# A mixture-of-experts layer: shared-expert work moved out of the item loop, first rows read earlier, last quads in halves

### What does this kernel compute?

```python
x = x + linear_attention(layernorm(x))        # 4096 tokens of 128, 16 heads
z = layernorm(x)
logits = z @ router_w.T                       # 16 experts
top_vals, top_idx = top_k(logits, 2)
gates = sigmoid(top_vals)
gate, up = split(z @ gate_up_w[e])            # for each chosen expert e, 128 -> 2 x 128
moe = sum over the two of gates * ((silu(gate) * up) @ down_w[e])
shared = (silu(z @ shared_gate_w.T) * (z @ shared_up_w.T)) @ shared_down_w.T   # 256 wide
out = x + moe + shared
```

### Which lines change?

Seven shared halves run before the items instead of six, nine after the loop instead of eight, and none in the loop. The halves use two SBUF buffers each for activation and product, and the last three early ones write their down products to banks of their own. The rows of the first three items are loaded when the tokens of quads 0 to 6 have landed, if those quads alone fill the item (a small count, `first_need`, says so); the others wait for quad 7 as well. GpSimd waits at every second block in the middle, where it waited at every fourth. The last two quads are read, summed and stored by halves. A few filler products (`hold`) are put between TensorE's steps of the table. `WHOLE` is 6, `FIRST` 3.

```diff
-AHEAD = 6
-PIECES = TURNS - 1
-AFTER = AHEAD + PIECES // 2
+AHEAD = 7
 WLEAD, YLEAD = 4, 5
 SPAN = 144
+WHOLE = 6
+FIRST = 3
+DONE_FIRST = 16
+DUE = {3: (0,), 2: (1,), 1: (2, 3)}
 PARTS = 3
 PAD_ROWS = 8
 YROW = D + 2
 T_ROW, T_EXP, T_Y = 0, 1, 2
-LAST = [b for b in range(BLOCKS) if b < 4 or b >= BLOCKS - 4 or (not 16 <= b < 52 and b % 2 == 1) or b % 4 == 3]
+LAST = [b for b in range(BLOCKS) if b < 4 or b >= BLOCKS - 4 or b % 2 == 1]
...
-        sh_s, sh_h = rq, eq
+        sh_s = [rq[:, :], rk[:, :, :].rearrange("p t c -> p (t c)")]
+        sh_h = [eq[:, :], ek[:, :, :].rearrange("p t c -> p (t c)")]
...
-        piece = (pKVN[:, 2, :], pKVN[:, 3, :])
         late = [(flat(pKVN[:, 2:4, :]), flat(pN[:, 0:2, :])), (pQ[:, :], flat(pN[:, 2:4, :]))]
         pSD = pAT[:, 0:2 * D]
+
+        def banks_of(i):
+
+            return early[i % 3] if i < AHEAD else late[i % 2]
+
+        def down_bank(i):
+
+            if AHEAD - 3 <= i < AHEAD:
+                return early[i % 3][0 if i % 3 == 0 else 1][:, 0:2 * D]
+            return banks_of(i)[0][:, 0:2 * D] if i == HALVES - 1 else pSD
...
-            def load(it, at, first):
+            def load(it, at):
                 for j in range(BODY):
-                    if j % 2 == 0 and not first:
+                    if j % 2 == 0:
 
                         sp.wait_ge(s_acc, it * BODY + (j + 2 - BODY))
                     sp.dma_start(XS[:, j, :], routed[bass.ds(at[j], P), :]).then_inc(xs[j], 16)
 
             sp.wait_ge(t_table, 2)
             at = rows(0)
+            sp.wait_ge(t_first, 4)
+            need = nc.values_load_multi_w_load_instructions(first_need[0:1, :], engines=(sp.engine,), min_val=1,
+                                                            max_val=2)[1]
             sp.wait_ge(t_pads, 16 * EXPERTS)
-            for s_ in scat:
-                sp.wait_ge(s_, 16 * QUAD * TOP_K * NQ // 2)
-            load(0, at, True)
+            for j in range(FIRST):
+                sp.wait_ge(rows_in, need[j])
+                sp.dma_start(XS[:, j, :], routed[bass.ds(at[j], P), :]).then_inc(xs[j], 16)
+            sp.wait_ge(rows_in, 1)
+            sp.wait_ge(scat_last, 16 * QUAD * TOP_K)
+            for j in range(FIRST, BODY):
+                sp.dma_start(XS[:, j, :], routed[bass.ds(at[j], P), :]).then_inc(xs[j], 16)
             with sp.Fori(1, TURNS) as it:
-                load(it, rows(it), False)
+                load(it, rows(it))
...
-            for q in range(NQ):
+            for q in range(WHOLE):
                 sp.dma_start(YL[:, q, :].rearrange("p (b f) -> p b f", b=SPQ), res_v[q]).then_inc(yl[q], 16)
+            for i in range(2 * WHOLE, HALVES):
+                sp.dma_start(YL[:, i // 2, (i % 2) * TOP_K * HALF:(i % 2 + 1) * TOP_K * HALF],
+                             res_v[i // 2, :, i % 2, :]).then_inc(yh[i], 16)
...
+                    if q == NQ - 1 and t == 2:
+
+                        pool.wait_ge(scat[0], 16 * QUAD * TOP_K * NQ // 2)
+                        pool.wait_ge(scat[1], 16 * QUAD * TOP_K * (NQ // 2 - 1))
+                        pool.sem_inc(rows_in, 1)
                     for k in range(TOP_K):
                         nc.gpsimd.indirect_dma_start(
                             routed, bass.IndirectOffsetOnAxis(ap=ROWS[:, q, t, k:k + 1], axis=0),
-                            Z[:, q, t, k, :], None).then_inc(scat[q % 2], 16)
+                            Z[:, q, t, k, :], None).then_inc(scat[q % 2] if q < NQ - 1 else scat_last, 16)
 
 
             pool.wait_ge(t_table, 2)
-            need = nc.values_load_multi_w_load_instructions(done[0:1, :], engines=(pool.engine,), min_val=1, max_val=ITEMS)[1]
+            need = []
+            for part in (done[0:1, 0:DONE_FIRST], done[0:1, DONE_FIRST:]):
+                need += nc.values_load_multi_w_load_instructions(part, engines=(pool.engine,), min_val=1, max_val=ITEMS)[1]
+            wait_apart(pool, scat_last, 16 * QUAD * TOP_K)
+            pool.sem_inc(rows_in, 1)
...
-            def shared(count, banks, width):
-                act.wait_ge(h_gu, count + 1)
-                wait(act, h_h, count)
-                nc.scalar.activation(sh_s[:, 0:2 * width], banks[0][:, 0:2 * width], ACT.Silu).then_inc(h_silu, 1)
+            def shared(i):
+
+                act.wait_ge(h_gu, i + 1)
+                wait(act, h_h, i - 1)
+                nc.scalar.activation(sh_s[i % 2], banks_of(i)[0], ACT.Silu).then_inc(h_silu, 1)
 
             for i in range(AHEAD):
-                shared(i, early[i % 3], HALF)
+                shared(i)
 
             def body(it, first):
                 for j in range(BODY):
                     n = it * BODY + j
-                    if not first and j == 5:
-                        shared(it + (AHEAD - 1), piece, P)
...
                 act.wait_ge(c_out, q + 1)
                 act.dma_start(out_v[q], quad(X1, q).rearrange("p (b f) -> p b f", b=SPQ)).then_inc(s_out, 16)
-            act.wait_ge(s_out, 16 * NQ)
+            for i in range(2 * WHOLE, HALVES):
+                act.wait_ge(c_out, i - WHOLE + 1)
+                act.dma_start(out_v[i // 2, :, i % 2, :], X1[:, i * HALF:(i + 1) * HALF]).then_inc(s_out, 16)
...
+            def shared_h(i):
+
+                dve.wait_ge(h_silu, i + 1)
+                wait(dve, h_d, i - 1)
+                nc.vector.tensor_tensor(sh_h[i % 2], banks_of(i)[1], sh_s[i % 2], ALU.mult).then_inc(h_h, 1)
+
+            def shared_add(i):
+                dve.wait_ge(h_d, i + 1)
+                x1 = X1[:, bass.ds(i * HALF, HALF)]
+                nc.vector.tensor_tensor(x1, down_bank(i), x1, ALU.add).then_inc(h_add, 1)
...
+            nc.vector.tensor_copy(first_all[:, :], pZ[0:1, 256:273]).then_inc(t_first, 1)
             nc.vector.tensor_copy(cnt_e[:, :], pZ[0:EXPERTS, 0:P]).then_inc(t_cnts, 1)
-            early_h(0)
+
+            dve.wait_ge(t_first, 1)
+            nc.vector.tensor_tensor(first_count[:, :], first_all[:, 0:1], first_all[:, EXPERTS:], ALU.subtract).then_inc(t_first, 1)
+            dve.wait_ge(t_first, 2)
+            nc.vector.tensor_scalar(first_late[:, :], CN[0:1, C_FIRST:C_FIRST + FIRST], first_count[:, :], None,
+                                    ALU.is_gt).then_inc(t_first, 1)
+            dve.wait_ge(t_first, 3)
+            nc.vector.tensor_scalar(first_need[:, :], first_late[:, :], 1.0, None,
+                                    ALU.add).then_inc(t_first, 1)
+            shared_h(0)
...
+            for i in range(3, AHEAD - 1):
+                shared_h(i)
+                if i < AHEAD - 2:
+                    shared_add(i - 1)
+            shared_h(AHEAD - 1)
+            for i in range(AHEAD - 3, AHEAD):
+                shared_add(i)
...
-                    if not first and j == 6:
-                        shared_h(it + (AHEAD - 1), piece, P)
-                    if not first and j == 9:
-                        shared_add(it + (AHEAD - 1), (it + (2 * AHEAD - 1)) * P, P)
...
+            def total_half(i):
+                dve.wait_ge(yh[i], 16)
+                dve.wait_ge(h_add, i + 1)
+                x1 = X1[:, i * HALF:(i + 1) * HALF].rearrange("p (t c) -> p t c", t=HALF // P)
+                y = y_of[:, i // 2, 2 * (i % 2):2 * (i % 2) + 2, :, :]
+                nc.vector.tensor_tensor(x1, x1, y[:, :, 0, :], ALU.add).then_inc(c_sum, 1)
+                dve.wait_ge(c_sum, i - WHOLE + 1)
+                nc.vector.tensor_tensor(x1, x1, y[:, :, 1, :], ALU.add).then_inc(c_out, 1)
+
+            for i in range(AHEAD, HALVES):
+                shared_h(i)
+                if i > AHEAD:
+                    shared_add(i - 1)
+                for q in DUE.get(HALVES - i, ()):
                     total(q)
-            shared_add(count_of(HALVES - 1), (HALVES - 1) * HALF, HALF)
-            for q in range(due(HALVES - 1 - AFTER), NQ):
-                total(q)
+            total(4)
+            total(5)
+            shared_add(HALVES - 1)
+            for i in range(2 * WHOLE, HALVES):
+                total_half(i)
...
+            def shared_gu(i, parts=range(4)):
+                if i >= AHEAD:
+                    wait(pe, h_h, i - 1)
+                else:
+                    wait(pe, h_h, i - 2)
+                for part in parts:
+                    f, w0, bank = part // 2, (F_SG, F_SU)[part % 2], banks_of(i)[part % 2]
+                    l = nc.tensor.matmul(bank[:, f * HALF:(f + 1) * HALF], WF[:, w0 + f * P:w0 + (f + 1) * P],
+                                         ZT[:, bass.ds(i * HALF, HALF)], start=True, stop=True)
...
+            def shared_d(i, free=0):
+                pe.wait_ge(h_h, i + 1)
+                wait(pe, h_add, i - free)
+                for t in range(HALF // P):
                     for f in range(2):
-                        l = nc.tensor.matmul(pSD[:, t * D:(t + 1) * D],
-                                             sh_h[:, f * width + t * P:f * width + (t + 1) * P],
```

(109 more changed lines are left out.)

### What did one profiled run look like?

The page is one execution under the profiler, slowest core; times in us unless marked ns, Lnnn a source line. Parts: engine busy times, 40 slices in busy tenths (PEclk is TensorE's granted clock), DMA queues, the critical chain, the costliest instruction groups (busy, mean ns, idle before and its releaser), DMA issues.

```text
span 318.3 us, 5357 instructions
## 1 busy us (share of the span) xinstructions
PE 241.5 (76%) x1340; PEld 194.3 (61%) x1341; DVE 163.2 (51%) x755; ACT 127.3 (40%) x343; POOL 122.9 (39%) x132
## 2 busy tenths in 40 slices
PE   6999966875858495929668897875987988479970
PEld 2577755654746383618457776763966777268960
DVE  5778955483637354334424453452344445142596
ACT  2878761466434230321125553452443435132210
POOL 0000173736454554647004454444345544733000
PEclk9999995869697869887989997997897979969995
DMA  8999820101010101114252332322323321102954
GB/s 254 417 221 251 300 89 19 54 21 53 25 42 25 45 27 42 33 36 126 79 127 66 83 92 72 87 68 58 75 75 84 91 61 55 49 25 80 395 188 165
DMA packets 26779, 33.07 MB, mean 104 GB/s; under 512 B 4467, under 2 KB 20982, under 8 KB 26630
## 3 DMA queue, kind: packets, MB, share of 16 engines
q1 hardware_dynamic: 20054, 21.69, 23.5%
q0 software_dynamic: 4096, 8.46, 8.0%
q10 hardware_dynamic: 2608, 2.68, 2.5%
HBM read 15.74 MB, written 12.75 MB: 89 GB/s over the span
## 4 chain that ended last, share of the span: by engine, by line
PE 67%; issue 15%; DVE 8%; ACT 4%; another core or an unknown queue 4%; DVEq 0%; ACTq 0%
PE pZ L1109 7%; PE pQ L1109 7%; PE pKVN L965 6%; PE pKV L925 5%; PE pKVN L1117 4%; PE pN L915 4%; PE pKVN L915 4%; PE pZ L904 3%; PE pN L1117 3%; PE pT L1103 3%; PE pN L1016 3%; PE pKV L955 2%; PE pN L981 2%; PE pN L1103 2%
## 5 line engine op out<-in xcount | busy, mean ns | idle before, releaser
L331 POOL DMA_INDIRECT routed<-ZB,ROWS x64 | 61.4, 959 | 90.1 <-DVE ROWS L639 73.0
L341 POOL DMA_INDIRECT results<-Y x64 | 61.2, 957 | 77.0 <-DVE Y L771 61.1
L1109 PE MATMUL pZ<-WF,attT 128*128 x80 | 28.8, 445 | 5.5 <-ACT attT L439 3.5
L766 DVE SCALAR_TENSOR_TENSOR Y<-pKVN,XS,Y 128x128 f32 x40 | 14.1, 351 | 36.7 <-PE pKVN L1117 12.0
L1109 PE MATMUL pQ<-WF,attT 128*128 x80 | 28.8, 444 | 3.7 <-ACT attT L439 3.3
L766 DVE SCALAR_TENSOR_TENSOR Y<-pN,XS,Y 128x128 f32 x40 | 14.0, 351 | 30.3 <-PE pN L1117 13.4
L439 ACT COPY attT<-pN 128x256 f32<-128x256 f32 (+1 forms) x41 | 15.1, 368 | 26.6 <-PE pT L1103 12.7
L439 ACT COPY attT<-pT 128x256 f32<-128x256 f32 (+1 forms) x42 | 15.2, 362 | 23.7 <-PE pN L1103 6.9
L925 PE MATMUL pKV<-WF,eq 128*128 128x128 f32 x128 | 19.1, 293 | 6.3 <-DVE X L782 6.3
L925 PEld LDWEIGHTS pKV<-WF,eq 128*128 128x128 f32 x128 | 17.5, 204 | 7.8 <-DVE eq L776 7.4
L965 PE MATMUL pKVN<-WA,XNT 128*128 128x256 f32 x64 | 21.9, 503 | 0.0
(11 more groups left out here) (161 smaller groups left out, 543.7 us busy)
## 6 DMA issues: line engine op xcount, KB each, us to landing
XS<-routed SPq DMA_DIRECT2D x80, 65.0 KB
Y<-pad SPq DMA_DIRECT2D x1, 4160.0 KB
ZB<-results SPq DMA_DIRECT2D x8, 512.0 KB, 7.2
WF<-w_ffn SPq DMA_DIRECT2D x1, 3456.0 KB, 14.4
routed<-pad SPq DMA_DIRECT2D x33, 65.0 KB, 13.0
X<-x SPq DMA_DIRECT2D x8, 256.0 KB, 5.2
out<-X ACTq DMA_DIRECT2D x8, 256.0 KB, 2.2
routed<-ZB,ROWS POOLq DMA_INDIRECT x64
```

Source lines behind the costliest of these rows:

```text
L331: nc.gpsimd.indirect_dma_start(routed, bass.IndirectOffsetOnAxis(ap=ROWS[:, q, t, k:k + 1], axis=0), Z[:, q, t, k, :], None).then_inc(scat ...
L341: nc.gpsimd.indirect_dma_start(results, bass.IndirectOffsetOnAxis(ap=Y[:, b * YROW + D:b * YROW + D + 1].bitcast(U32), axis=0), Y[:, b * Y ...
L766: nc.vector.scalar_tensor_tensor(part, pY[j % 2], XS[:, j, D + 1:D + 2], part, ALU.mult, ALU.add).then_inc(s_y, 1)
L1109: nc.tensor.matmul(pGU[j % 2][:, 0:2 * EXP_DIM], xhT[:, j % 2, 0, :], WF[:, bass.ds(w, 2 * EXP_DIM)], start=True, stop=True).then_inc(s_gu, 1)
```

### How fast was the old version?

| what | before |
|---|---|
| time of the profiled execution | 320.42 us |
| its span | 318.3 us |
| PE busy | 241.5 us (76%) |
| PEld busy | 194.3 us (61%) |
| DVE busy | 163.2 us (51%) |
| ACT busy | 127.3 us (40%) |
| POOL busy | 122.9 us (39%) |
| chain that ended last | PE 67%, issue 15%, DVE 8%, ACT 4% |

### What was predicted before the run?

Three stretches were taken to matter: early shared halves, the item loop, and late halves with VectorE's final sums. 320.4 - 0.5 - 4.5 + 3.5 = 318.9 us, rounded down to 318.4 us, range 311.5 to 323.5.

### Did it help?

Change in run time: +1.9%.

The changed kernel takes 327.16 us (median of 12 executions, 323.82 to 330.77); the kernel before, taken again beside it, 322.33 us. The ratio is 1.0191, with a 95% interval from 1.0134 to 1.0249: slower by about 6 us. It was forecast at 318.4 us. The times in this document are medians of all executions, while the ratios compare only those within 1.5% of a kernel's fastest, which leaves out more of the kernel before's, so that each ratio lies 0.1 to 0.8% above that of its two medians (here 1.0150, or 4.8 us).

A forecast was written before the change was run, and what follows sets the result against it.

The forecast's parts named there:

- the loop gives back 4.5 us: In the item loop: four turns without shared gate, up and down products each save 1.1 us, 4.5 us in all.
- a fetch of register values: In the loop on TensorE: a fetch partly hidden under the shared products shows without them, so 1.1 us a turn is counted.
- the strongest way to end slower: Loop's idle time sets its pace, nothing returns, late stage paid in full, front 3 us longer: about 327 us; slower 0.08.
- the rows' early load changes nothing: At the front: loading three rows before quad 7's tokens land removes a wait taken not to be the last one.
- the tail, +3.5 us: Behind the loop: ninth half 2.62 us, later VectorE sums 1.3 us more, smaller last stores perhaps 0.4 us back; +3.5 us.
- The smaller stores: At the kernel's end: smaller last stores give back perhaps 0.4 us.
- the seventh early half is nearly free: Before the items: it adds about 2.6 us of TensorE work, but second buffers and spare PSUM banks let steps overlap.
- The start 0.5 us earlier: At the front: the expert items start 0.5 us earlier at best.
- the last shared add: At the front: it begins at 163.41 us after a wait for TensorE, and the items follow it.

### Why was the prediction wrong?

**The main cause.** The change gains nothing in the loop, and it adds two waits outside it. Loads of rows now wait for GpSimd's register reads, and the final sums are put off until VectorE works alone. With both waits taken out again the kernel took 320.65 us beside 322.82 us of the kernel before, a ratio of 0.9996 (0.9938 to 1.0053), where the change as it was measured 1.0191. Nothing else was altered, so taking out these two is enough to remove the slowdown, and what is left of the change is neither gain nor loss that can be measured: the ninth late half at 2.6 us stands against the sums, 5.9 us of VectorE from the start of the last product where the kernel before has 8.1. How the loss divides between the two is not settled. Against 1.0191, the early increment alone was worth 3.6 us and the earlier sums alone 1.6 us (four executions). GpSimd's old, shorter list of waits alone, which leaves the sums late and shortens SyncE's wait by 2.2 us, was worth 4.2 us. Together that is 9.4 us, more than the 6.2 lost.

**Step that failed first: the loop gives back 4.5 us.** I had priced the four shared pieces, one in each of the loop's turns 1 to 4, at 1.1 us a turn. Removed from the kernel before and computed nowhere, they gave back nothing: 327.87 us beside 327.0, ratio 1.0071 (1.0015 to 1.0126). Moved behind the loop they cost 2.4 us, close to what two more late halves less the earlier sums come to in the trace (2 x 2.62 - 2.7 us); an interval of 1.6 us to either side makes part of this closeness luck.

The rows show where three parts of the price went. First, I saw that a fetch of register values would stand bare without the pieces and took it as smaller than it is. TensorE's queue reads its table once a turn, in 1.4 to 1.6 us, and the piece's gate and up products lay beside it: 4.5 us of them in four turns gave back 0.9 us. Second, the granted clock was lower without the pieces, 0.869 on average over ten executions against 0.881 over 25, and in the profile, one of a slow execution, TensorE's busy time in the loop fell by 2.7 us for about 7 us of products taken out. Third, the loop does not run at TensorE's pace. At the steady pitch of 0.87 us, 16 items would take 14 us; 80 items took 122.8 us from the first transpose to the last gather in the changed kernel, 24.6 us a turn, with TensorE busy 75% of that time and 80% before. From the kernel before to the changed one its busy time there fell by 6.1 us and the loop by 0.4 us. In the two profiles 29 and 30 of the 79 steps between the items' gathers were longer than 1.5 us, and above the pitch of 0.87 they held 45.3 and 41.6 us. At most 13.6 us of the former is the lower clock, an estimate from the loop's granted 0.89 (0.11 x 123.2 us), so the clock is not the whole of it.

VectorE's gated add alone stood 18.5 us in nine waits that no engine ended in the kernel before, and 18.7 us in ten in the kernel without pieces. In the changed kernel it was 6.9 us in six, with a loop as long, so these waits alone do not set its time. I saw this idle time and named it as the strongest way to end slower, at about 327 us, with a chance of 0.08 for slower. The time came out there, at 327.16 us; I should have let the idle time decide the term.

What ends the waits without a named engine no run here shows. The Trainium skill ("Runtime: NRT & Kernel Launch", section "Instruction fetch mechanics") says that an engine's program is streamed into a small memory in 16 KiB blocks and that the cost of crossing a block is "mostly hidden". The loop's gaps would fit instructions that come late, but the trace gives this no support. Among the DMA packets it lists a kind "instruction", seven of them from 160 to 292 us in the kernel before, and none falls in the two longest of these waits (213.9 to 218.4 and 274.5 to 279.7 us). It names only two queues of this kind, and no run here varied the length of the program by itself, so the page's word is neither borne out nor refuted.

**Step that failed second: the rows' early load changes nothing.** I checked the pad writes, which end at 156.0 us in the changed kernel, and took the new wait as harmless. I overlooked what the counter `rows_in` waits for. GpSimd sends its second increment only after it has read 36 counts into registers, and a row that quads 0 to 6 do not fill needs that increment. Here the third item misses by two tokens, 382 of 384. SyncE stood 7.3 us for it in two profiles of the changed kernel and 6.2 us in the one with the sums earlier, and since its queue is in order, thirteen more loads stood behind. TensorE got the third item 3.11 and 4.87 us after the second, where it takes 1.13 us with the increment sent early. VectorE's first gathered item followed the first transpose by 7.9 and 9.9 us, against 4.5 us in both kernels with the increment sent early and 5.7 us in the kernel before. In the timed runs the edit was worth 1.1%, about 3.6 us, with intervals that overlap a little.

Part of that comes through TensorE's clock. In the changed kernel TensorE was busy 1.1 of the 3 us before 169 us and then idle until 169.28, for 1.8 us. From 169 to 173 us, right after the wait, the granted clock was 0.57 on average (the page's scale has 1.0 for 2.4 GHz and 0.5 for 1.2 GHz), and a transpose took 0.42 us; with the early increment it was 1.0 in the same stretch, and a transpose took 0.27 us. In the second profile of the changed kernel it was 0.50 from 172 to 176 us.

**Step that was mis-sized: the tail, +3.5 us.** The ninth half cost its 2.62 us. Behind the start of its product VectorE then worked 9.8 us, against 8.1 before, so the sums cost 1.8 us where I had 1.3. The smaller stores gave back the 0.4 us that I had taken: 2.2 us from VectorE's end to the span's end, 2.6 before. That makes +4.0 us. What I did not ask is whether that order is forced. With one quad summed after each of the halves 10 to 15 the stretch was 5.9 us and the pitch still 2.62 us, so putting the sums off costs 4.0 us in the trace. The timed runs of that kernel, four in number, can't confirm the size. The start of the late stage also came later in the profile, 4.4 us from the last gather to the first late product on VectorE instead of 2.8; the kernels without pieces, with the old order of sums, had 3.9 and 4.2 us there, so I don't put this down to the change.

**Step that held: the seventh early half is nearly free.** In the changed kernel and its variants the first transpose comes 8.2 to 9.9 us after the table is ready, in the kernel before 8.6 and in its two variants 8.5 and 10.1 us, although the changed ones do one half more. No run separates the second pair of buffers from the rest of the change, so its part is not shown. The start 0.5 us earlier that I had forecast isn't seen: the first transpose came at 166.03 us in the profile of the changed kernel and at 163.88 before. In both it follows the end of TensorE's first read of its table by 0.1 us (164.4 and 162.3 us, 1.55 us each), so the rows put that read last, and not, as I wrote, the last shared add.

**The sum.** Forecast: -0.5 - 4.5 + 3.5 = -1.5 us. With the loop at zero and 3.6 us for the rows it would have been 6.6 us, and +6.2 us was measured (1.91% of 322.33; 4.8 us by the two medians).

### What carries over to other kernels?

Before pricing work that leaves a loop, compare the loop's measured time per item with its steady pitch (here 1.54 and 0.87 us): where the former is much longer, the work may be filler, and moving it to a stage that this engine bounds costs its full price. Look also at what stands beside the work, here a register read of 1.4 us, and price what will be bare without it. When a semaphore is added to a path, follow the producer's program order up to the increment, register reads included, and work the condition out for the inputs at hand: a guard that misses by two tokens pays the whole wait, and an in-order queue passes it on to everything behind. Spread final sums into the windows of the stage before; a queue of them behind the last product is added whole.

### What did the runs show of the hardware?

- GpSimd read values from SBUF into registers one every 0.23 us, behind a load of 1.3 us for each of two groups. The increment behind 36 values came 11.0 us after the first load began, behind 27 values 8.9 us; SyncE waited 7.3 and 5.1 us.
- TensorE's queue took 1.4 to 1.6 us to read a turn's expert offsets. Products of 1.06 to 1.15 us issued ahead of this read lengthened the time up to the next turn's first transpose by 0.1 to 0.3 us.
- VectorE repeatedly stood with its input ready and no engine that the profile names as the releaser: 3.2 us in the gap of the kernel without pieces (236.23 to 239.42). In the changed kernel it stood idle 7.0 us before the table's first step at 152.85 us, the last 4.8 of them with the input ready, and in the profiles of the seven later runs 4.4 to 6.4 us at the same step. In the kernel before it stood 2.8 us in this stretch, one product later.
- With 48 matmuls of about 7 us taken out of the loop, the granted clock was 0.869 on average over ten executions, where it was 0.881 over 25 with them. The kernel became no faster.
